# Gate, up and down products of a transformer layer as one Strassen level, with inner operands kept in DRAM

### Which function is being tuned?

```python
x  = L0_attn_X
xn = _layernorm(x)
x  = x + attn(xn) + ffn(xn)

# attn(X): 16 heads of 128, a layernorm of its own, rotary turn of Q and K
qkv = einsum('bsd,df->bsf', Xn, W_in)
ctx = softmax(Q @ K.T / sqrt(128)) @ V
attn = einsum('bsd,df->bsf', ctx, W_out) + X

# ffn(h): integer weights 0..255, I = 8192, H = 2048
Wg = (gate_w - 128) * gate_scale[:, None]      # (I, H), the same for up; down is (H, I)
g = einsum('bsh,ih->bsi', h, Wg)
u = einsum('bsh,ih->bsi', h, Wu)
ffn = einsum('bsi,hi->bsh', silu(g) * u, Wd)
```

### What was edited?

The three products of the feed-forward part each go by one Strassen level: both operands are cut in 2x2 blocks, seven products of block sums take the place of eight, and the four output blocks are sums of them. The operand sums:

- inputs: seven bf16 operands `xop` of 4096 columns, all 1024 rows at once, made once by VectorE (`xsum_vector`);
- weights: raw bf16 pieces of 1 MB (`rawp`, 64 for gate and up, 32 for down), from which ScalarE takes 128 (`center_scalar`) and VectorE makes five sums of 1024 columns (`wsum_vector`), for every unit;
- inner activations: VectorE makes five sums per block (`hsum_vector`); they are stored in DRAM (`hops`) and read back in four slabs, each as two halves (`load_h`).

There are 64 gate and up units and 32 down units (4 slabs of 8), each of seven products of 8 matmuls. A unit has three accumulators, in pairs of banks (`ba`, `bb`, `bc`). Product 5 is copied out of `ba`, products 3 and 6 are added on to it; `bb` takes products 2, 4 and 7 and is read after each. Down results of a slab go to DRAM (`accd`) and come back for the next slab, as four float32 tiles of 256 KB per unit each way. The output product no longer stays in SBUF: it is added to the scaled input row in 32 tiles that are stored in DRAM (`att`) and read in the last slab. The two products for the zero point (`L702`, `L695`) are gone. The diff, cut to its core:

```diff
+NU = 64
+RING = 6
+def builds(u):
+    if u < 61:
+        return [u + 2]
+    return {61: [63, 64], 62: [65], 63: [66, 67]}.get(u, [u + 4] if u < 92 else [])
+def down(u):
+    return (u - NU) // 8, (u - NU) // 4 % 2, (u - NU) % 4
...
-        din("gbp", [32, 128, 4096], BF16)
-        din("ubp", [32, 128, 4096], BF16)
-        din("dwp", [16, 128, 8192], BF16)
+        din("rawp", [96, 128, 4096], BF16)
...
+        d["hops"] = nc.dram_tensor("hops", [8, 128, 7, 8, 256], BF16, kind="Internal").ap()
+        d["att"] = nc.dram_tensor("att", [32, 128, 512], F32, kind="Internal").ap()
+        d["accd"] = nc.dram_tensor("accd", [8, 128, 2048], F32, kind="Internal").ap()
...
+        for u in range(NU):
+            for t in builds(u):
+                self.load_raw(e, t)
+            if u % 2 and u >= 3:
+                self.store_h(e, u // 2 - 1)
+            if u == 40:
+                self.load_h(e, 0, 0)
+        self.store_h(e, 31)
+        for u in range(NU, NU + 32):
+            s, cp, tp = down(u)
+            if cp == 0 and tp == 0:
+                self.load_h(e, s, 1)
+            for t in builds(u):
+                self.load_raw(e, t)
+            if u >= NU + 7 and u < NU + 31:
+                self.load_acc(e, u + 1)
+            if cp == 1 and tp == 2 and s < 3:
+                self.load_h(e, s + 1, 0)
+            if u == NU + 20:
+                for i in range(2):
+                    e.dma_start(out=self.dsc[i][:, :], in_=d["dsp"][2 * i, :, :]).then_inc(self.s_ds[i], 16)
+            if u == NU + 28:
+                e.wait_ge(self.s_ws, 96)
+                for i in range(2):
+                    e.dma_start(out=self.dsc[2 + i][:, :], in_=d["dsp"][2 * i + 1, :, :]).then_inc(self.s_ds[2 + i], 16)
+        for i in range(2):
+            e.wait_ge(self.s_st[i], 64 * 4)
...
+        e.dma_start(out=dst[:, 0:2048], in_=self.d["rawp"][t, :, 0:2048]).then_inc(self.s_lp[t % 2], 16)
+        e.dma_start(out=self.trans[t % 2][:, :], in_=self.d["rawp"][t, :, 2048:4096]).then_inc(self.s_lt[t % 2], 16)
...
+    def store_h(self, e, j):
+        e.wait_ge(self.s_hc, j + 1)
+        for i in range(2):
+            e.dma_start(out=self.d["hops"][2 * (j // 8) + i, :, :, j % 8, :],
+                        in_=self.hout[j % 2][:, :, 256 * i:256 * i + 256]).then_inc(self.s_hs[j % 2], 16)
+    def load_h(self, e, s, i):
+        for p in range(2):
+            e.wait_ge(self.s_hs[p], 32 * (4 * s + 4))
+        if s:
+            e.wait_ge(self.s_m[7], NU + 8 * s - 2 + 2 * i)
+        elif i:
+            e.wait_ge(self.s_m[7], NU)
+        for k, (lo, hi) in enumerate(((0, 3), (3, 7))):
+            e.dma_start(out=self.hh[i][:, lo:hi, :, :], in_=self.d["hops"][2 * s + i, :, lo:hi, :, :]
+                        ).then_inc(self.s_hl[i][k], 16)
+    def load_acc(self, e, u):
+        s, cp, tp = down(u)
+        if u < NU + 26:
+            e.wait_ge(self.s_os[u % 2], 16 * ((u - NU) // 2))
+        else:
+            e.wait_ge(self.s_st[u % 2], 64 * ((u - NU - 24) // 2))
+        e.dma_start(out=self.ring[u % 2][:, :], in_=self.d["accd"][4 * cp + tp, :, :]).then_inc(self.s_al[u % 2], 16)
...
     def ffn_tensor(self, e):
...
+        e.wait_ge(self.s_or, 31)
+        for u in range(NU + 32):
+            if u == 0:
+                e.wait_ge(self.s_xq[0], 32)
+            if u == 1:
+                e.wait_ge(self.s_or, 32)
+            if u <= NU:
+                if u < NU:
+                    e.wait_ge(self.s_ws, u + 1)
+                else:
+                    e.wait_ge(self.s_cp, NU + 4)
+            elif (u - NU) % 4 == 0:
+                e.wait_ge(self.s_ws, u + 4)
+            if u >= NU:
+                s, cp, tp = down(u)
+                if cp == 0 and tp % 2 == 0:
+                    e.wait_ge(self.s_hl[tp // 2][0], 16 * (s + 1))
+            if u >= 2:
+                e.wait_ge(self.s_c22, u - 1)
+            self.product(e, u, 5, self.ba[u % 2], True)
+            if u >= 2:
+                e.wait_ge(self.s_c11, u - 1)
+            self.product(e, u, 2, self.bb[u % 2], True)
+            if u:
+                self.finish_tensor(e, u - 1)
+            if u == 0:
+                e.wait_ge(self.s_xs, 5)
+            if u == NU:
+                e.wait_ge(self.s_ws, NU + 4)
+            if u >= 2:
+                e.wait_ge(self.s_q, u - 1)
+            self.product(e, u, 1, self.bc[u % 2], True)
+            if u >= NU:
+                s, cp, tp = down(u)
+                if cp == 0 and tp % 2 == 0:
+                    e.wait_ge(self.s_hl[tp // 2][1], 16 * (s + 1))
+            e.wait_ge(self.s_am5, u + 1)
+            self.product(e, u, 3, self.ba[u % 2], False)
+            e.wait_ge(self.s_m25, u + 1)
+            self.product(e, u, 4, self.bb[u % 2], False)
+        self.finish_tensor(e, NU + 31)
+    def finish_tensor(self, e, u):
+        e.wait_ge(self.s_c12, u + 1)
+        self.product(e, u, 6, self.ba[u % 2], False)
+        e.wait_ge(self.s_c21, u + 1)
+        self.product(e, u, 7, self.bb[u % 2], False)
+    def product(self, e, u, k, dst, start):
+        if u < NU:
+            o = 1024 * {3: 0, 4: 1, 1: 2, 2: 3, 5: 4, 6: 5, 7: 6}[k]
+            w = self.gset[u % 4]
+            for c in range(8):
+                m = e.matmul(dst[:, :], w[:, o + c * 128:o + c * 128 + 128], self.xop[k][:, c * 512:c * 512 + 512],
+                             start=(start and c == 0), stop=(c == 7), skip_group_check=not start)
+        else:
+            s, cp, tp = down(u)
+            op = (5, 2, 1, 3, 4, 6, 7).index(k)
+            o = 1024 * {2: 0, 5: 1, 1: 2, 3: 3, 4: 4, 6: 5, 7: 6}[k]
+            for c in range(8):
+                w = self.dset[4 * cp + c // 2]
+                lo = 128 * (tp % 2)
+                m = e.matmul(dst[:, :], self.hh[tp // 2][:, op, c, lo:lo + 128],
+                             w[:, o + c % 2 * 512:o + c % 2 * 512 + 512],
+                             start=(start and c == 0), stop=(c == 7), skip_group_check=not start)
+        m.then_inc(self.s_m[k], 1)
...
+    def wsum_vector(self, e, t):
+        r = self.trans[t % 2]
+        e.wait_ge(self.s_cp, t + 1)
+        if t < NU:
+            w = self.gset[t % 4]
+            e.wait_ge(self.s_ct, t + 1)
+            e.tensor_add(w[:, 4096:5120], w[:, 0:1024], r[:, 1024:2048])
+            e.tensor_add(w[:, 3072:4096], w[:, 1024:2048], r[:, 0:1024])
+            e.tensor_add(w[:, 2048:3072], w[:, 0:1024], w[:, 1024:2048])
+            e.tensor_sub(w[:, 5120:7168], r[:, :], w[:, 0:2048]).then_inc(self.s_ws, 1)
+        else:
+            w = self.dset[4 * ((t - NU) // 4 % 2) + t % 4]
+            e.tensor_add(w[:, 2048:3072], w[:, 0:1024], w[:, 1024:2048])
+            e.wait_ge(self.s_ct, t + 1)
+            e.tensor_sub(w[:, 3072:4096], r[:, 0:1024], w[:, 1024:2048])
+            e.tensor_sub(w[:, 4096:5120], r[:, 1024:2048], w[:, 0:1024])
+            e.tensor_add(w[:, 5120:7168], r[:, :], w[:, 0:2048]).then_inc(self.s_ws, 1)
     def ffn_vector(self, e):
...
+        for u in range(NU + 32):
+            if u >= NU + 10:
+                e.wait_ge(self.s_pq, 2 * (u - NU - 9))
+            e.wait_ge(self.s_m[2], u + 1)
+            e.wait_ge(self.s_am5, u + 1)
+            e.tensor_add(self.q[u % 2][:, :], self.bb[u % 2][:, :], self.m5[:, :]).then_inc(self.s_m25, 1)
+            if u:
+                self.corner_vector(e, u - 1)
+            e.wait_ge(self.s_m[1], u + 1)
+            e.wait_ge(self.s_m25, u + 1)
+            e.tensor_sub(self.q[u % 2][:, :], self.bc[u % 2][:, :], self.q[u % 2][:, :]).then_inc(self.s_q, 1)
+            if u >= NU + 8:
+                self.side_vector(e, u)
+            if u % 2 == 0 and 2 <= u <= NU:
+                self.hsum_vector(e, u // 2 - 1)
+            for t in builds(u):
+                self.wsum_vector(e, t)
+        self.corner_vector(e, NU + 31)
+    def hsum_vector(self, e, j):
+        o, t = self.hout[j % 2], self.ht[j % 2]
+        e.wait_ge(self.s_h, 4 * j + 4)
+        e.tensor_add(o[:, 0, :], o[:, 3, :], t[:, 512:1024])
+        e.tensor_add(o[:, 1, :], t[:, 0:512], o[:, 4, :])
+        e.tensor_add(o[:, 2, :], o[:, 3, :], o[:, 4, :])
+        e.tensor_sub(o[:, 5, :], t[:, 0:512], o[:, 3, :])
+        e.tensor_sub(o[:, 6, :], t[:, 512:1024], o[:, 4, :]).then_inc(self.s_hc, 1)
+    def corner_vector(self, e, u):
+        a, b, q = self.ba[u % 2], self.bb[u % 2], self.q[u % 2]
+        if u < NU:
+            j = u // 2
+            if u % 2:
+                dst = (self.up[2], self.up[3])
+                if j:
+                    e.wait_ge(self.s_h, 4 * j)
+            else:
+                r = self.ring[j % 2]
+                dst = (r[:, 1024:1536], r[:, 1536:2048])
+                if j >= 2:
+                    e.wait_ge(self.s_h, 4 * (j - 1))
+            e.wait_ge(self.s_m[6], u + 1)
+            e.wait_ge(self.s_q, u + 1)
+            e.tensor_add(dst[0][:, :], a[:, :], q[:, :]).then_inc(self.s_c22, 1)
+            e.wait_ge(self.s_m[7], u + 1)
```

(227 more changed lines are left out.)

313 lines of the change are left out of this document (110 added, 203 removed).

### What does the profiler show before the change?

The page is one execution under the profiler, slowest core; times in us unless marked ns, Lnnn a source line. Parts: engine busy times, 40 slices in busy tenths (PEclk is TensorE's granted clock), DMA queues, the critical chain, the costliest instruction groups (busy, mean ns, idle before and its releaser), DMA issues.

```text
span 2695.7 us, 33628 instructions; the slowest of 8 cores (2564.4 to 2695.7 us)
## 1 busy us (share of the span) xinstructions
PE 2509.3 (93%) x11896; PEld 1218.4 (45%) x11896; DVE 738.2 (27%) x760; ACT 773.1 (29%) x1227; POOL 518.8 (19%) x480
## 2 busy tenths in 40 slices
PE   4668999999999999789999999899979999998996
PEld 2344555454646556234444444344434444443442
DVE  5432655565555767620000000011100000000111
ACT  4234545454555656511111111000011111110000
POOL 1232222313132330411111111000111111110100
PEclk9677888888888999899999999999989999999998
DMA  7522211111112210562334433355343433434453
GB/s 236 172 79 68 63 51 52 51 52 52 52 52 67 65 43 12 178 203 86 143 139 156 156 136 146 129 191 191 129 158 154 156 143 139 157 125 160 166 198 109
DMA packets 82368, 324.28 MB, mean 120 GB/s; under 512 B 9376, under 2 KB 13600, under 8 KB 59168
## 3 DMA queue, kind: packets, MB, share of 16 engines
q1 hardware_dynamic: 72992, 305.35, 32.0%
q10 hardware_dynamic: 9216, 16.78, 2.3%
HBM read 305.84 MB, written 16.25 MB: 119 GB/s over the span
## 4 chain that ended last, share of the span: by engine, by line
PE 88%; DMA 5%; DVE 3%; issue 1%; ACT 1%; POOL 1%; SPq 1%; ACTq 0%; DVEq 0%; POOLq 0%
PE bank L667 32%; PE bank L688 17%; PE bank L493 13%; PE bank L488 9%; PE bank L546 4%; PE bank L583 4%; PE bank L645 2%; DMA wof<-wop 2%; DMA xst<-xb 1%; PE bank L597 1%; DVE bst L748 1%; PE bank L702 1%; PE bank L529 1%; DMA xns<-xnst 1%; ACT xn L946 1%
## 5 line engine op out<-in xcount | busy, mean ns | idle before, releaser
L667 PE MATMUL bank<-xnfm,wstage 128*128 128x512 bf16 x4096 | 909.0, 380 | 21.3 <-ACT sgp L1050 12.4
L667 PEld LDWEIGHTS bank<-xnfm,wstage 128*128 128x128 bf16 x4096 | 401.5, 98 | 508.3 <-issue 28.1
L688 PE MATMUL bank<-wstage,hfm 128*128 128x512 bf16 x2048 | 451.6, 382 | 13.5 <-DMA wstage<-dwp 13.5
L1016 ACT ACTIVATE ebig<-bank,biasc 128x512 bf16<-128x512 f32 x512 | 350.2, 687 | 389.2 <-PE bank L546 379.6
L493 PE MATMUL bank<-xn,wbf 128*128 128x512 bf16 x1536 | 441.6, 424 | 6.5 <-ACT xn L946 6.5
L488 PE MATMUL bank<-wbf,xn 128*128 128x256 bf16 x2048 | 291.5, 298 | 29.8 <-POOL wbf L1139 26.6
L1114 POOL TENSOR_TENSOR hfm<-sgp,sup 128x512 bf16<-128x512 f32 x128 | 161.9, 1265 | 807.2 <-ACT sup L1053 807.2
L688 PEld LDWEIGHTS bank<-wstage,hfm 128*128 128x128 bf16 x2048 | 198.7, 98 | 258.1 <-issue 26.4
L887 DVE CAST hsr<-bank 1x512 bf16<-1x512 f32 x2 | 1.4, 678 | 993.6 <-PE bank L702 993.6
L488 PEld LDWEIGHTS bank<-wbf,xn 128*128 128x128 bf16 x2048 | 217.6, 106 | 119.2 <-issue 70.5
L493 PEld LDWEIGHTS bank<-xn,wbf 128*128 128x128 bf16 x1536 | 163.1, 106 | 235.7 <-issue 191.0
(11 more groups left out here) (75 smaller groups left out, 1277.8 us busy)
## 6 DMA issues: line engine op xcount, KB each, us to landing
wstage<-gbp SPq DMA_DIRECT2D x64, 1024.0 KB, 4.8
wstage<-ubp SPq DMA_DIRECT2D x64, 1024.0 KB, 6.9
wstage<-dwp SPq DMA_DIRECT2D x32, 2048.0 KB, 8.5
wf<-wip SPq DMA_DIRECT2D x192, 256.0 KB, 3.4
xt<-xb SPq DMA_DIRECT2D x16, 1024.0 KB, 12.1
wof<-wop SPq DMA_DIRECT2D x64, 256.0 KB, 3.9
xst<-xb ACTq DMA_DIRECT2D x32, 256.0 KB, 5.5
out<-out_acc ACTq DMA_DIRECT2D x32, 256.0 KB, 3.2
```

Of the source, the lines that this page charges most:

```text
L667: m = e.matmul(dst[:, :], src[:, c * 256 + i2 * 128:c * 256 + i2 * 128 + 128], self.xnfm[:, c * 1024 + tg * 512:c * 1024 + tg * 512 + 512] ...
L688: m = e.matmul(self.pd[tb][:, :], self.hfm[:, (pc * 16 + i) * 512 + tb * 128:(pc * 16 + i) * 512 + tb * 128 + 128], self.dw2[par][:, i * 5 ...
L1016: e.activation(self.ebig[:, kb * 512:kb * 512 + 512], self.psc[n % 2][:, :], AF.Exp, bias=self.biasc[g % 2][:, hh:hh + 1], scale=SCALE).th ...
```

### How fast was the old version?

| what | value |
|---|---|
| time of the kernel, median of 3 runs | 2583.99 us (2580.61 to 2729.11) |
| the profiled execution, span of the slowest core (core 2) | 2695.7 us |
| the same execution, median of die 0 / of die 1 | 2690.6 / 2578.1 us |
| core 5 of it: span, mean granted clock | 2564.4 us, 0.972 |
| page of core 2, busy: PE / DVE / ACT / POOL | 2509.3 / 738.2 / 773.1 / 518.8 us |
| page of core 2, data moved | 324.28 MB, mean 120 GB/s |
| chain that ended last on core 2: PE in all / gate and up / down | 88% / 32% / 17% |

### What did the forecast say?

The prediction took TensorE to bound the feed-forward part, with the down units' DMA traffic as the tight place. Its sum was 2584 - 212 + 20 + 46 + 12 = 2450 us, range 2375 to 2540.

### Faster or slower?

The edit saved 1.4% of the run time.

The kernel after takes 2551.31 us (median of 4 runs) where before took 2583.06 us: a ratio of 0.9864, 95% interval 0.9841 to 0.9888. It is faster by 1.4%, 32 us, where I had forecast 134 us, and 11 us beyond the upper end of my range; it lies within 2%, to which I had given 0.1.

The account below looks back on a forecast made before the run.

Parts of the forecast that it names:

- That matmuls bound, and 200 us of them go: Feed-forward part: TensorE bounds it; 6304 matmuls, about 1360 us, become 5376, or 1160 us, taking 200 us off the path.
- 20 us for VectorE: Feed-forward units: VectorE needs about 10.4 us per 12.1 us unit, but does not quite fit in the last slab; 20 us added.
- the bound I took from a sum with a float32 result: VectorE's weight sums: 5120 columns per unit take at most 6 us, by 2473 ns for 2048.
- The old waits: Feed-forward part before: some 24 us of waits like those around the first down stage, half of them given back.
- the down term: Down units: 130 MB in 387 us is the tight place; 46 us for rate and 12 us for bursts are added.
- 46 us on the rate: Down units: 130 MB need 336 GB/s, but 300 at a full DMA share gives 433 us, 46 us too long.
- 12 us on loads that come in bursts: Down units: bursts, and partial results fetched only once the one before in the same buffer is stored, add 12 us.
- My case for no gain: Down at only 240 GB/s takes 542 us and TensorE gets less clock: 2562 us; no chance of its own given.

### Why was the prediction wrong?

**The main cause.** The change removes what it should: 928 matmuls, 200 us on core 5, and 72 us of waits and lower clock that stood around the products before. It gives back 185 us in the down units, 42 us before the first gate product and 11 us in gate and up. In the down units TensorE waits for weights that come too late: 76.6 us at seven starts of groups, six of them 7 to 21 us (a group is the four units, 224 matmuls, that use one set of four weight pieces). Two things make them late, and each is worth about as much. The last pieces of a set are asked for in the last two units before the set is due, behind other requests of SyncE, which goes through its requests in the order of its program: with two pieces asked for a unit earlier, the same bytes, the kernel took 2494 us in place of 2551. And the reloads of inner operands, halves of 3.7 MB, go out just before weight requests, which then land after 13 to 17 us where others take 4 to 9: without six of these loads, 22 MB, it took 2489 to 2494 us. With both edits, and a change of ScalarE's order that brought nothing by itself, it took 2456 to 2465.

**That matmuls bound, and 200 us of them go: right.** 3584 gate and up matmuls run at 0.2157 us with 3.3 us of waits, in 780 us. VectorE and ScalarE hold up beside them, and I had given 20 us for VectorE, for the last slab above all, where gate and up lost 10.7 in all and VectorE was busy for 80.7 of the 167 us of the last slab. A weight sum of 1024 bf16 columns takes 685 ns, half of the bound I took from a sum with a float32 result (2473 ns for 2048). The Trainium skill (VectorE: DVE Perf Modes, The perf-mode tier table) gives 1224 ns for a bf16 `tensor_tensor` of 2048 and 2293 ns for float32; this trace agrees for bf16, with 1219 ns for 2048 columns in gate and up (1352 for the same sum in the down units).

**The old waits: mis-sized.** I gave back 12 us of them, half of the 24 that one stretch of before showed. There was a second such stretch at the end of the kernel before, in the columns of the stretches above:

```profile
2330.00:2565.00 235.00, 211.88 (x967) 93.08 (x965) 34.70 (x48) 0.00 (x0) 20.24 (x16) 0.96 0.48 161
```

The clock was 0.96 in both. In all 72.3 us stood beyond the matmuls on core 5, and the sum, which adds the waits of the new kernel by themselves, should have taken off all of it. This error hid a part of the miss: on core 5 the kernel gained 35 us and not 134, as the down units cost 127 us and the output stage 42 more than my sum had, the old waits gave 60 more, and gate and up cost 9 less than the 20.

**The step that failed: the down term.** I put 46 us on the rate (130 MB at 300 GB/s) and 12 us on loads that come in bursts and on partial results that wait for each other, 58 together; the down units lost 185. In their four middle groups they moved 236 GB/s at a DMA share of 0.64, so the engines were not full, and the same loads and stores moved at 266 GB/s once two requests came earlier. I computed a stage of chained requests as a stream. By stretches of core 5: 31 us in the first slab, where 18 us go on one wait for ScalarE, which stands waiting for weights asked for behind 3.7 MB of inner operands; 86 us in the four middle groups, those of the second and third slab (69.9 us each against 48.3); 67 us in the last slab. My case for no gain had named nearly these numbers: 240 GB/s, 155 us too long, 15 us of clock, 2562 us in all. It came near the time, but it took 240 GB/s for what down gets, and the same transfers went faster in another order. Within the middle, what each thing is worth for a group of 224 matmuls:

| what was changed | group on core 5, us | mean of eight cores, us | kernel, us |
|---|---|---|---|
| nothing | 69.9 | 71.5 | 2551 |
| stores ahead of centring on ScalarE | 68.6 | 69.3 | 2552, 2555 |
| weights asked for a unit earlier | 60.3 | 61.5 | 2494 |
| both of these | 59.3 | 59.8 | 2484, 2497 |
| inner operands of slabs 1 to 3 not loaded | 60.5 | 61.0 | 2489 to 2494 |
| both, and these not loaded | 52.8 | 53.3 | 2456 to 2465 |
| both, and 38 of 50 MB of partial results not moved | 52.6 | 52.6 | 2448 to 2457 |
| nothing, and 25 MB copied from DRAM to DRAM besides | 88.3 | 88.7 | 2657 to 2661 |
| the matmuls alone | 48.3 | 48.3 | |

A group loses 21.5 us. The late request is worth 9.5 of them and the reloads of inner operands 9.3; both together, with ScalarE's order, 17.0. Of the 11.0 us that are left with the requests moved and ScalarE's order changed, 6.4 go without the reloads and 6.7 without most of the partial results, more than 11.0 in sum, so the two overlap; they were not taken away together. Bytes do matter to the kernel as changed, and more than I believed: 25 MB copied besides cost 108 us. I read it so that each transfer there is a link of the chain; no run shows it, and a copy loads DRAM twice. Once the weights are asked for in time, 38 MB fewer bring only 40 us.

**The term that was missing: the output stage, 42 us.** The sum had nothing for it. (38.6 us of them are the stage itself, 3.5 came earlier.) Before, the output product stayed in SBUF; after, each of its tiles waits for an input row that is fetched, scaled, added, and stored from six buffers, and the first rows are only asked for when attention has ended. TensorE in that stage, core 5 after:

```profile
1051.00 1.01 PE L731 MATMUL bank<-wob,ctxf 128*128 128x512 bf16 x2 [5.67 <-DVE xr L989]
1057.34 1.01 PE L731 MATMUL bank<-wob,ctxf 128*128 128x512 bf16 x2 [5.33 <-DVE xr L989]
...
1066.83 1.01 PE L731 MATMUL bank<-wob,ctxf 128*128 128x512 bf16 x2 [5.80 <-DVE xr L989]
...
1106.53 31.15 PE L731 MATMUL bank<-wob,ctxf 128*128 128x512 bf16 x128 [6.32 <-POOL wob L1465]
1144.65 29.93 PE L731 MATMUL bank<-wob,ctxf 128*128 128x512 bf16 x128 [6.97 <-POOL wob L1465]
```

Waits for rows are 19.5 us, waits for output weights 13.3 us, and the granted clock of the stage is 0.85 where it was 1.00; for that, TensorE is busy 99.7 us with 408 matmuls where it was 89.0 us with 406. With three quarters of the new stores left out the stage ended only 6 us sooner, so the bytes of the stores are not the main part. The rest is open: the rows are fetched late, and ScalarE, which scales them, stood 69.7 us in all until a store had landed and freed one of the six buffers, and 23.2 for the rows themselves. Neither was taken away.

**Clock: in part foreseen.** My sum had no term for it; only the case for no gain had one, 15 us. The granted clock of the middle down units was 0.87 (0.98 with the reloads and the late requests gone), and it is low where the engine has stood idle: behind the wait of 10 us that ends at 2151.73 the first ten matmuls follow each other at 0.43 us, twice 0.2157, the lower of the two levels (1.2 and 2.4 GHz). Busy time there was 208.8 us for 896 matmuls, 15.5 more than at full clock, so of 86 us lost 71 are waits and 15.5 are longer busy time, most of it clock.

**What stays open.** The last slab lost 67 us. With the requests moved and ScalarE's order changed, issuing the last slab's output stores and attention loads from SyncE in place of ScalarE left the kernel at 2493 to 2497 us, where it had taken 2484 and 2497, so the theory that ScalarE's order alone holds it is not borne out. With the requests on SyncE, the chain of what ended last goes from a load of an attention tile to GpSimd's add and to the next load, seven times in the last 60 us; it points to the two buffers of the attention tiles; the four scalings on VectorE and the bytes are not ruled out.

### What carries over to other kernels?

Where products are cheap and operands come through DRAM, a byte count over a stage is not enough: write down for each load when it is requested, behind what in its engine's order, and how long landing and preparation take, and compare that with when it is due. Moving two requests by one unit was worth as much here (57 us) as leaving out 22 MB of loads that went ahead of such requests (61 us), and more than leaving out 38 MB afterwards (40 us). And a change that frees SBUF by sending a result through DRAM has to be costed in the stage that makes the result, too.

### What I had not expected of the hardware

A copy of 25 MB from DRAM to DRAM beside the other transfers lengthened the kernel by 108 us, though the DMA share was 0.74 in its stretch and another order of the same kernel had reached 0.79: a share well below 1 is no sign that more traffic is free. Neither the share nor the 234 GB/s show that a copy moves its bytes twice on the DRAM side (25 MB more read and 25 MB more written in the page's totals). VectorE's sum of bf16 tiles into bf16 took 1219 ns for 2048 columns, half of the 2473 ns with a float32 result.
